# Summing low and high shares in the same PSUM columns: three matmuls of 129, 128 and 129 columns in place of two of 257 and 129

## The chip, the cores and the metric

The kernel runs on one core of a Trainium2 chip. The metric is the time of one execution on the device in microseconds (us), as the median of several runs. One execution is recorded by the hardware profiler; all rows below come from it.

## The reference

The input is x (3327 tokens of 128 values) and an adjacency matrix adj (3327 x 3327, about 1% ones, ones on the diagonal). One layer is computed:

```python
f = layernorm(x)
att = softmax(where(adj > 0, cosine(f @ Wk.T, f @ Wq.T), -9e15), axis=1)
prop = att @ f                                # a row without neighbours keeps f
x = x + 0.5 * prop + 0.5 * f
z = layernorm(x)
x = x + sum over the top 2 of 64 experts of gate * (relu(z @ W1 + b1) @ W2 + b2)
```

All in float32. The kernel keeps that accuracy on TensorE's 16-bit path by splitting values into a high and a low fp16 part.

## The kernel before, in words

Tokens are padded to 3328 = 26 tiles of 128. **Setup** (0 to about 62 us) makes f, its two fp16 parts and the transposed, normalised q and k. The tile `fx` holds for every token 257 values: the low part of f (128), the high part (128) and a one. **Attention** goes over 13 blocks of two query tiles. In a block, step k of 13 handles two key tiles: TensorE adds mask and scores into one of three PSUM score banks (lines 618 and 621, ten matmuls), ScalarE takes the exponential twice, as fp32 `p32` and as fp16 `phi` (lines 848 and 849), VectorE subtracts them to get the low part `plo` (line 1004, `low`), and TensorE accumulates exponentials times `fx` (`accumulate`, lines 639 and 641). TensorE runs `scores` two steps ahead of `accumulate`. The accumulator `acc[odd]` of a block has four groups to fill per step, for two key tiles times two query tiles i. For each, the high exponentials meet all 257 columns, and the low exponentials the last 129 (high part and one). So columns 0 to 127 hold the low part's share, 128 to 255 the high part's, and 256 the sum of the exponentials. Each `mm` comes with its own weight load of the 128 x 128 stationary tile. The two query tiles have a PSUM bank each, so two accumulators take four of the eight banks; three are for the scores and one for the routing.

**Routing** of block e runs inside block e + 1, spread over its steps k (`route_step` of VectorE, ScalarE and TensorE, written out by hand in each engine's own order). On VectorE: at k = 0 the denominators (lines 1025 to 1028); at k = 2, once GpSimd has the residual ready (`u_s`), v = low share / denominator + residual (line 1039); at k = 3 x = high share / denominator + v (line 1045) and its bn_stats (1052); at k = 4 bn_aggr (1058); at k = 6, after GpSimd's second norm (`r2_s` and `pstep_s`), the normalised rows (1064); at k = 7 and 8 TensorE transposes them and makes logits; at k = 9 to 12 VectorE finds choices, gates and row positions. VectorE also converts the next block's adjacency to a mask, in four pieces at k = 1, 5, 7 and 8 (line 943).

GpSimd's order in a block is: residual (lines 475, 481, 484; the last two wait for the guard values of line 1026), the four indirect scatters of the previous block's routed rows (line 508), the second norm (489, 491, waiting for line 1058), the payload (495, then 500 after line 1064). In the last block the order differs: the scatters come last, eight of them.

After the last block the routing of that block runs alone. The expert stage and the final sum follow; they use the same PSUM banks under the names `hp`, `yp`, `cbp` and `b2p`. The middle ten or so blocks are a hardware loop of two blocks per turn on each engine. `stay_awake` issues matmuls without a use while TensorE would be idle.

Of the kernel before, what the change touches and what calls it, by code (L numbers as in the profile page):

```python
# [22 lines left out]
N_TOK, D, HID, N_EXP = 3327, 128, 256, 64  # L23
P = 128
# [15 lines left out]
FXC = 2 * D + 1  # L40
# [6 lines left out]
def gnn_moe_program(nc, x_in, adj_in, wqk_in, wr_in, br_in, w1_in, w2_in, b2_in, out):  # L47
    fp32, bf16, fp16 = mybir.dt.float32, mybir.dt.bfloat16, mybir.dt.float16
    i32, u32 = mybir.dt.int32, mybir.dt.uint32
    ALU, ACT, AX = mybir.AluOpType, mybir.ActivationFunctionType, mybir.AxisListType  # L50
    ds = bass.ds

    with ExitStack() as ctx:
        def sb(name, shape, dt):
            return ctx.enter_context(nc.sbuf_tensor(name, shape, dt))

        def sem(name):
            return ctx.enter_context(nc.semaphore(name))


        x_sb = sb("x_sb", [P, TILES, D], fp32)
        fx = sb("fx", [P, TILES, FXC], fp16)
# [42 lines left out]
        phi = sb("phi", [P, 3, 512], fp16)  # L105
        plo = sb("plo", [P, 3, 512], fp16)
# [4 lines left out]
        id16 = sb("id16", [P, P], fp16)  # L111
# [17 lines left out]
        guard = sb("guard", [P, 2], fp32)  # L129
        den = sb("den", [P, 2, 2], fp32)  # L130
        g_sb = sb("g_sb", [P, 3, 2, D], fp32)
        v_sb = sb("v_sb", [P, 2, D], fp32)
        st2 = sb("st2", [P, 2, 6], fp32)
        mv2 = sb("mv2", [P, 2, 2], fp32)
        ve2 = sb("ve2", [P, 2], fp32)
# [40 lines left out]
        yt = scratch("yt", YT_ROWS, D)  # L176


        score = [ctx.enter_context(nc.psum_tensor(f"score{i}", [P, 512], fp32)) for i in range(3)]
        acc = [ctx.enter_context(nc.psum_tensor(f"acc{i}", [P, 2, 512], fp32)) for i in range(2)]  # L180
        route = ctx.enter_context(nc.psum_tensor("route", [P, 512], fp32))

        ftp = [score[0], score[1]]
        qkp = [acc[0][:, 0, :], acc[0][:, 1, :]]
        qtp = [acc[1][:, c, :].bitcast(fp16).rearrange("p (u q n) -> p u q n", u=2, q=4) for c in range(2)]

        xtp = [score[0], score[1]]
        hp = [[acc[0][:, 0, :], acc[0][:, 1, :]], [acc[1][:, 0, :], acc[1][:, 1, :]]]
        yp = [score[2], route]

        cbp = [score[0], score[1]]
        b2p = [acc[c // 2][:, c % 2, :] for c in range(4)]


        x_in_s = [sem(f"x_loaded{c}") for c in range(len(X_CHUNKS))]
# [10 lines left out]
        bn_s = sem("x_row_stats")  # L206
        hi_s = sem("high_parts_made")
        half_s = sem("first_choice_added")
        v_s = sem("low_share_added")
        st2_s = sem("x1_row_stats")  # L210
        tix_s = sem("choices_found")
        lgb_s = sem("logits_biased")
# [66 lines left out]
        def slot(b_odd, k):  # L279
            return (k + b_odd) % 3  # L280
# [12 lines left out]
        def at_once(eng):  # L293
            eng.wait_ge(const_s, 1)
# [257 lines left out]
        def _(pe):  # L552
            mm = nc.tensor.matmul
# [4 lines left out]
            def stay_awake(bank, lhs, rhs, n):  # L558
                for _ in range(n):
                    mm(bank, lhs, rhs, start=True, stop=True)  # L560
# [64 lines left out]
            def accumulate(b, odd, k):  # L625
                p = b * PAIRS + k
                r = slot(odd, k)
                if k == 0 and not (isinstance(b, int) and b < 2):
                    pe.wait_ge(accread_s, b - 1)
                if isinstance(b, int) and b == 0:  # L630
                    pe.wait_ge(fx_s, k + 1)
                    if k == 0:
                        pe.wait_ge(qn_s, PAIRS)
                pe.wait_ge(lo_s, p + 1)
                for j in range(2):
                    t = 2 * k + j
                    for i in range(2):
                        w = slice(256 * j + P * i, 256 * j + P * i + P)
                        mm(acc[odd][:, i, 0:FXC], phi[:, r, w], fx[:, t, :],  # L639
                           start=(t == 0), stop=False, skip_group_check=True)  # L640
                        last = mm(acc[odd][:, i, D:FXC], plo[:, r, w], fx[:, t, D:FXC],  # L641
                                  start=False, stop=(t == TILES - 1), skip_group_check=True)
                last.then_inc(pv_s, 1)

# [41 lines left out]
            def body(b, odd, routed=True, ahead=True):  # L686
                for k in range(PAIRS):
                    if routed:
                        route_step(b - 1, 1 - odd, k)
                    if k + 2 < PAIRS:  # L690
                        scores(b, odd, k + 2)
                    elif ahead:
                        scores(b + 1, 1 - odd, k + 2 - PAIRS)
                    accumulate(b, odd, k)
# [5 lines left out]
                    body(it * 2 + u, u)  # L700
            body(BLOCKS - 1, 0, ahead=False)
            pe.wait_ge(accread_s, BLOCKS - 1)
            idle = acc[1][:, 0, 0:2 * P], id16[:, :], fx[:, 0, 0:2 * P]
            stay_awake(*idle, 40)
            for k in range(PAIRS):
                route_step(BLOCKS - 1, 0, k)
# [3 lines left out]
            for n, c in enumerate((csum[:, :], c_all[:, 0, 0, :], c_all[:, 0, 1, :])):  # L710
                last = mm(score[0][:, 0:N_EXP], ones[:, :], c, start=(n == 0), stop=(n == 2))
# [4 lines left out]
            for c in range(2):  # L716
                last = mm(score[1][0:1, P * c:P * c + P], tv[:, c:c + 1], id32[:, :], start=True, stop=True)
# [60 lines left out]
            for m in range(BLOCKS):  # L778
# [5 lines left out]
                for t in range(2):  # L784
                    last = mm(b2p[m % 4][:, P * t:P * t + P], combt[:, m % 2, t, :], b2[:, :], start=True, stop=True)
# [136 lines left out]
        def _(dve):  # L922
            V = nc.vector
# [3 lines left out]
            def link(ins):  # L927
                count[0] += 1
                ins.then_inc(chain_s, 1)
                dve.wait_ge(chain_s, count[1] + count[0])  # L930
# [15 lines left out]
            def row_moments(m):  # L946
                for c, (t0, _) in enumerate(X_CHUNKS):
                    if t0 == 2 * m:
                        dve.wait_ge(x_in_s[c], 16)
                for t in (2 * m, 2 * m + 1):  # L950
                    V.bn_stats(stats[:, t, :], x_sb[:, t, :]).then_inc(bn_s, 1)
                dve.wait_ge(bn_s, 2 * m + 2)
                for t in (2 * m, 2 * m + 1):
                    last = V.bn_aggr(moments[:, t, :], stats[:, t, :])
                last.then_inc(stats_s, 1)
# [63 lines left out]
            def route_step(e, odd, k, last_block=False):  # L1019
                a = acc[odd]  # L1020
                tiles = ds(e * 2, 2)
                if k == 0:
                    dve.wait_ge(pv_s, e * PAIRS + (PAIRS + 3))

                    link(V.tensor_scalar(den[:, 0, :], a[:, :, 2 * D], 0.0, 0.5, ALU.is_le, ALU.mult))
                    V.tensor_scalar(guard[:, :], den[:, 0, :], 0.5, None, ALU.add).then_inc(den_s, 1)  # L1026
                    link(V.tensor_scalar(den[:, 1, :], a[:, :, 2 * D], 1e-30, 2.0, ALU.max, ALU.mult))
                    link(V.reciprocal(den[:, 0, :], den[:, 1, :]))
                if k == 2 and last_block:
                    dve.wait_ge(pstep_s, e * 4 + 2)  # L1030
                    dve.wait_ge(den_s, e + 1)
                    for t in range(2):
                        last = V.scalar_tensor_tensor(g_sb[:, 2, t, :], g_sb[:, 0, t, :], guard[:, t:t + 1],
                                                      x_sb[:, 2 * e + t, :], ALU.mult, ALU.add)
                    last.then_inc(u_s, 1)
                if k == 2:
                    dve.wait_ge(u_s, e + 1)
                    for t in range(2):
                        last = V.scalar_tensor_tensor(v_sb[:, t, :], a[:, t, 0:D], den[:, 0, t:t + 1],
                                                      g_sb[:, 2, t, :], ALU.mult, ALU.add)  # L1040
                    last.then_inc(v_s, 1)
                if k == 3:
                    dve.wait_ge(v_s, e + 1)
                    for t in range(2):
                        last = V.scalar_tensor_tensor(x_sb[:, ds(e * 2 + t, 1), :].rearrange("p o d -> p (o d)"),
                                                      a[:, t, D:2 * D], den[:, 0, t:t + 1],
                                                      v_sb[:, t, :], ALU.mult, ALU.add)
                    last.then_inc(accread_s, 1)
                    at_once(dve)
                    dve.wait_ge(accread_s, e + 1)  # L1050
                    for t in range(2):
                        last = V.bn_stats(st2[:, t, :], x_sb[:, ds(e * 2 + t, 1), :])
                    last.then_inc(st2_s, 1)
                if k == 4:
                    at_once(dve)
                    dve.wait_ge(st2_s, e + 1)
                    for t in range(2):
                        last = V.bn_aggr(mv2[:, t, :], st2[:, t, :])
                    last.then_inc(mv_s, 1)
                if k == 6:  # L1060
                    dve.wait_ge(r2_s, e + 1)
                    dve.wait_ge(pstep_s, e * 4 + 4)
                    for t in range(2):
                        last = V.tensor_scalar(pay[:, odd, t, 0, 0:D],
                                               x_sb[:, ds(e * 2 + t, 1), :],
                                               mv2[:, t, 0:1], r2[:, t:t + 1], ALU.subtract, ALU.mult)
                    last.then_inc(z_s, 1)
                if k == 9:
# [5 lines left out]
                    for t in range(2):  # L1074
                        last = V.max(top[:, t, :], lg[:, t, :])
                    link(last)
                    V.tensor_tensor(gap[:, :], top[:, :, 1], top[:, :, 0], ALU.subtract)
                    for t in range(2):
                        last = V.max_index(tix[:, t, :], top[:, t, :], lg[:, t, :])
# [47 lines left out]
            start = count[0]  # L1127
# [90 lines left out]
            for c in range(2):  # L1218
                last = V.memset(y_sb[c][96:P, TILES - 1, :], 0.0)
# [58 lines left out]
```

## Time and profile before

| what | value |
|---|---|
| median of 3 runs | 549.94 us (547.5 to 550.8) |
| the profiled execution's own time | 550.21 us |
| its span, first to last instruction | 548.4 us |
| TensorE busy, matmuls and loads | 481.8 us (88%) and 416.8 us (76%), 4631 each |
| VectorE busy | 423.7 us (77%), 1193 instructions |
| ScalarE busy | 339.9 us (62%) |
| GpSimd busy | 281.5 us (51%) |
| granted TensorE clock, mean | 0.977 |

Busy times are unions of an engine's instructions. Matmuls are pipelined and each row of one contains its way through the array, so the distance between two starts tells the pace, not the duration. In the profile's rows L1004 is line 1004 of the kernel, PE is TensorE, PEld its weight loads, DVE VectorE, ACT ScalarE, POOL GpSimd; "x2" after a form says that two such instructions were merged into one row. "big" in a row is the large buffer that holds q, k, the raw adjacency and the masks.

### The profile page before, as it was taken

The page shows a single profiled execution, that of the slowest core. Times are in us where ns is not written, and L with a number is a line of the kernel's source. Part 1 is how long each engine was busy: PE and PEld are TensorE (multiplying, and loading weights), DVE is VectorE, ACT ScalarE, POOL GpSimd, SP SyncE. Part 2 cuts the span into 40 slices and gives each one's busy share as a digit, 9 for nine tenths or more (in the row PEclk, how much of TensorE's full clock was granted, in tenths as well). Part 3 has the DMA queues.
Part 4 walks back from the last instruction along what each step waited for, and adds up shares of the span by engine and source line. Part 5 has one row for each costly group of instructions (what it writes and reads, how often), then busy time and mean ns, then how long its engine had stood idle before and what let it go on. Part 6 is the DMA issues. An engine that isn't in the chain of part 4 may idle for free.

```text
span 548.4 us, 15637 instructions
## 1 busy us (share of the span) xinstructions
PE 481.8 (88%) x4631; PEld 416.8 (76%) x4631; DVE 423.7 (77%) x1193; ACT 339.9 (62%) x802; POOL 281.5 (51%) x345
## 2 busy tenths in 40 slices
PE   6765899999999999999999999978999999999970
PEld 4543799988888888878878788857888788888850
DVE  3896579988989889898988988864777667777626
ACT  3797676666566666666666666403777677777630
POOL 6896005436163351724517245152777777777740
PEclk9999799999999999999999999998999999999995
DMA  8990766574745638335263429413333333322129
GB/s 335 218 150 0 296 230 255 213 251 144 290 144 206 225 143 317 142 131 194 87 250 116 152 82 405 156 42 75 90 90 85 86 91 86 82 53 54 34 72 303
DMA packets 44554, 87.40 MB, mean 159 GB/s; under 512 B 6683, under 2 KB 36728, under 8 KB 39788
## 3 DMA queue, kind: packets, MB, share of 16 engines
q1 hardware_dynamic: 38668, 79.89, 45.1%
q0 software_dynamic: 5344, 6.91, 4.0%
q8 instruction: 16, 0.26, 0.2%
q10 hardware_dynamic: 512, 0.23, 0.1%
q14 instruction: 14, 0.11, 0.1%
HBM read 74.14 MB, written 16.96 MB: 166 GB/s over the span
## 4 chain that ended last, share of the span: by engine, by line
DVE 29%; PE 23%; issue 20%; POOL 17%; DMA 3%; DVEq 3%; SPq 2%; POOLq 1%; ACT 1%; ACTq 0%
PE acc L733 8%; POOL xs L508 7%; DVE plo L1004 6%; DVE big L943 5%; PE route L746 4%; PE score L746 3%; PE score L725 2%; POOL yt L541 2%; POOL w_sb L461 2%; PE score L621 2%; DVEq L322 2%; SPq L396 2%; DVE w_sb L978 1%; DVE w_sb L972 1%; POOL g_sb L481 1%
## 5 line engine op out<-in xcount | busy, mean ns | idle before, releaser
L848 ACT ACTIVATE p<-score 128x512 f32<-128x512 f32 x169 | 101.0, 597 | 102.3 <-PE score L621 89.8
L621 PE MATMUL score<-big 128*128 (+1 forms) x1014 | 159.4, 275 | 0.0
L639 PE MATMUL acc<-fx,phi 128*128 128x257 f16 x676 | 131.7, 275 | 10.3 <-DVE plo L1004 9.5
L541 POOL DMA_INDIRECT yt<-big x115 | 112.5, 978 | 44.2 <-ACT big L897 22.9
L1004 DVE TENSOR_TENSOR plo<-p,phi 128x512 f16<-128x512 f32 x169 | 120.5, 714 | 15.7 <-ACT phi L849 11.6
L641 PE MATMUL acc<-fx,plo 128*128 128x129 f16 x676 | 122.6, 220 | 0.0
L849 ACT ACTIVATE phi<-score 128x512 f16<-128x512 f32 x169 | 100.2, 593 | 0.0
L618 PE MATMUL score<-idm,big 128*128 128x128 bf16 x676 | 93.9, 221 | 0.0
L621 PEld LDWEIGHTS score<-big 128*128 128x128 f16 x1014 | 85.3, 99 | 4.5
L639 PEld LDWEIGHTS acc<-fx,phi 128*128 128x128 f16 x676 | 65.8, 97 | 29.9 <-DVE plo L1004 12.2
L481 POOL TENSOR_TENSOR g_sb<-g_sb,guard 128x256 f32<-128x256 f32 x12 | 7.3, 612 | 143.4 <-DVE guard L1026 143.4
L508 POOL DMA_INDIRECT xs<-pay,posi x52 | 70.3, 1352 | 15.2 <-issue 14.4
L733 PE MATMUL acc<-p 128*128 128x128 f32 x460 | 75.0, 286 | 0.3
L1184 DVE TENSOR_SCALAR p<-acc,p 128x128 f32<-128x128 f32 x115 | 40.2, 350 | 37.9 <-PE acc L733 31.2
L641 PEld LDWEIGHTS acc<-fx,plo 128*128 128x128 f16 x676 | 66.4, 98 | 1.2
L733 PEld LDWEIGHTS acc<-p 128*128 128x128 f32 x460 | 61.1, 193 | 6.8 <-issue 3.2
L618 PEld LDWEIGHTS score<-idm,big 128*128 128x128 bf16 x676 | 60.6, 100 | 6.0
L943 DVE TENSOR_SCALAR big<-big 128x1664 bf16<-128x1664 int32 x52 | 62.1, 1194 | 0.0
L890 ACT ACTIVATE p<-acc,p 128x128 f32<-128x128 f32 x115 | 42.2, 367 | 15.7 <-PE acc L733 12.8
L1178 DVE COPY p<-w_sb 128x258 f32 x115 | 39.9, 348 | 6.3 <-issue 2.0
L746 PE MATMUL route<-phi,p 128*128 128x128 f32 x228 | 35.5, 278 | 9.2 <-DVE phi L1190 7.7
L885 ACT ACTIVATE p<-score 128x128 f32<-128x128 f32 x115 | 31.0, 269 | 14.3 <-PE score L725 13.2
(136 smaller groups left out, 698.5 us busy)
## 6 DMA issues: line engine op xcount, KB each, us to landing
big<-adj_in SPq DMA_DIRECT2D x26, 1664.0 KB, 7.0
w_sb<-w_in SPq DMA_DIRECT2D x8, 1032.0 KB, 8.7
big<-xs SPq DMA_DIRECT2D x115, 65.0 KB, 1.9
xs<-padrow SPq DMA_DIRECT2D x1, 4160.0 KB, 30.2
big<-w_in SPq DMA_DIRECT2D x1, 3328.0 KB, 10.4
w_sb<-yt SPq DMA_DIRECT2D x4, 512.0 KB, 6.1
yt<-big POOLq DMA_INDIRECT x115, 2.2
big<-w_in SPq DMA_DIRECT2D x1, 1664.0 KB, 13.3
```

Of the source, the lines that this page charges most:

```text
L508: pool.indirect_dma_start(out=xs[:, :], out_offset=bass.IndirectOffsetOnAxis(ap=posi[:, odd, t, c:c + 1], axis=0), in_=pay[:, odd, t, c, : ...
L541: pool.indirect_dma_start(out=yt[:, :], out_offset=bass.IndirectOffsetOnAxis(ap=xg[:, c, D:D + 1].bitcast(i32), axis=0), in_=ys[:, c, :], ...
L618: mm(o[:, P * i:P * i + P], mask[odd][:, i, cols], idm[:, :], start=(j == 0 and i == 0), stop=False, skip_group_check=True)
L621: last = mm(o, qk[:, a, cols], qk[:, c, ds(b * 256, 256)], start=False, stop=(n == 2 and j == 1), skip_group_check=True)
L639: mm(acc[odd][:, i, 0:FXC], phi[:, r, w], fx[:, t, :], start=(t == 0), stop=False, skip_group_check=True)
L641: last = mm(acc[odd][:, i, D:FXC], plo[:, r, w], fx[:, t, D:FXC], start=False, stop=(t == TILES - 1), skip_group_check=True)
L733: last = mm(hp[c % 2][h][:, 0:P], w1s[:, c % 2, P * h:P * h + P], xt[:, c % 2, :], start=True, stop=True)
L746: last = mm(yp[c % 2][:, 0:D], ht[:, c % 2, h, :], w2s[:, c % 3, P * h:P * h + P], start=(h == 0), stop=(h == 1))
L848: A(p32[:, r, :], score[r][:, :], ACT.Exp)
L849: A(phi[:, r, :], score[r][:, :], ACT.Exp).then_inc(exp_s, 1)
L943: return V.tensor_scalar(mask[odd][:, s, cols], raw[:, s, cols], 0.0, 1.0, ALU.is_gt, ALU.subtract)
L1004: V.tensor_tensor(plo[:, r, :], p32[:, r, :], phi[:, r, :], ALU.subtract).then_inc(lo_s, 1)
```

## The change

The low and the high share of a tile are added into the same columns. Per group: high exponentials times (high part, one) into columns 0 to 128, high exponentials times low part into 0 to 127, low exponentials times (high part, one) into 0 to 128. The accumulator shrinks to 129 columns, so both query tiles lie in one bank, and only the block's first matmul carries the start flag. VectorE reads the sum once: the instruction of line 1039 and its semaphore go, and what stood at k = 3 and 4 is done at k = 2 and 3. The freed banks are named `spare` and `score[3]`; the score ring keeps its three buffers.

```diff
-        score = [ctx.enter_context(nc.psum_tensor(f"score{i}", [P, 512], fp32)) for i in range(3)]
-        acc = [ctx.enter_context(nc.psum_tensor(f"acc{i}", [P, 2, 512], fp32)) for i in range(2)]
+        score = [ctx.enter_context(nc.psum_tensor(f"score{i}", [P, 512], fp32)) for i in range(4)]
+        acc = [ctx.enter_context(nc.psum_tensor(f"acc{i}", [P, 2, 256], fp32)) for i in range(2)]
+        spare = ctx.enter_context(nc.psum_tensor("spare", [P, 512], fp32))
...
-        qkp = [acc[0][:, 0, :], acc[0][:, 1, :]]
-        qtp = [acc[1][:, c, :].bitcast(fp16).rearrange("p (u q n) -> p u q n", u=2, q=4) for c in range(2)]
+        accf = [a[:, :, :].rearrange("p i n -> p (i n)") for a in acc]
+        qkp = [accf[0], spare[:, :]]
+        qtp = [a.bitcast(fp16).rearrange("p (u q n) -> p u q n", u=2, q=4) for a in (accf[1], route[:, :])]
...
-        hp = [[acc[0][:, 0, :], acc[0][:, 1, :]], [acc[1][:, 0, :], acc[1][:, 1, :]]]
+        hp = [[accf[0], accf[1]], [spare[:, :], score[3][:, :]]]
...
-        b2p = [acc[c // 2][:, c % 2, :] for c in range(4)]
+        b2p = [accf[0], accf[1], spare[:, :], score[3][:, :]]
...
-                        mm(acc[odd][:, i, 0:FXC], phi[:, r, w], fx[:, t, :],
-                           start=(t == 0), stop=False, skip_group_check=True)
-                        last = mm(acc[odd][:, i, D:FXC], plo[:, r, w], fx[:, t, D:FXC],
+                        mm(acc[odd][:, i, 0:D + 1], phi[:, r, w], fx[:, t, D:FXC],
+                           start=(t == 0 and i == 0), stop=False, skip_group_check=True)
+                        mm(acc[odd][:, i, 0:D], phi[:, r, w], fx[:, t, 0:D],
+                           start=False, stop=False, skip_group_check=True)
+                        last = mm(acc[odd][:, i, 0:D + 1], plo[:, r, w], fx[:, t, D:FXC],
                                   start=False, stop=(t == TILES - 1), skip_group_check=True)
...
                 if k == 2:
                     dve.wait_ge(u_s, e + 1)
                     for t in range(2):
-                        last = V.scalar_tensor_tensor(v_sb[:, t, :], a[:, t, 0:D], den[:, 0, t:t + 1],
+                        last = V.scalar_tensor_tensor(x_sb[:, ds(e * 2 + t, 1), :].rearrange("p o d -> p (o d)"),
+                                                      a[:, t, 0:D], den[:, 0, t:t + 1],
                                                       g_sb[:, 2, t, :], ALU.mult, ALU.add)
-                    last.then_inc(v_s, 1)
-                if k == 3:
-                    dve.wait_ge(v_s, e + 1)
-                    for t in range(2):
-                        last = V.scalar_tensor_tensor(x_sb[:, ds(e * 2 + t, 1), :].rearrange("p o d -> p (o d)"),
-                                                      a[:, t, D:2 * D], den[:, 0, t:t + 1],
-                                                      v_sb[:, t, :], ALU.mult, ALU.add)
                     last.then_inc(accread_s, 1)
                     at_once(dve)
                     dve.wait_ge(accread_s, e + 1)
                     for t in range(2):
                         last = V.bn_stats(st2[:, t, :], x_sb[:, ds(e * 2 + t, 1), :])
                     last.then_inc(st2_s, 1)
-                if k == 4:
+                if k == 3:
                     at_once(dve)
                     dve.wait_ge(st2_s, e + 1)
```

The denominators are read from column D instead of 2 * D, and the matmuls of `stay_awake` write the same 256 columns of `acc[1]`.

## Rows read from the trace of the kernel before

**Rows 1.** Busy time by stretch: us, each engine's busy (instructions), granted clock, DMA share, GB/s.

```profile
82.00:102.00 20.00, 20.00 (x236) 18.47 (x234) 18.58 (x47) 13.36 (x26) 8.79 (x7) 1.00 0.76 285
103.00:333.00 230.00, 218.71 (x2448) 189.24 (x2446) 203.20 (x527) 145.03 (x280) 98.96 (x110) 1.00 0.49 180
```

**Rows 2.** Waits of VectorE and TensorE, 90 to 340 us: total, times, longest.

```profile
DVE pay L1064 <- POOL pay L495: 15.8, 11, 1.5
...
PE acc L639 <- DVE plo L1004: 8.4, 22, 0.7
```

**Rows 3.** Chain of waits, 190 to 250 us: start, us on the chain, what.

```profile
195.56 0.16 DVE den L1025
...
196.10 0.62 POOL g_sb L481
...
218.48 0.16 DVE den L1025
```

**Rows 4.** Timeline of VectorE, start of blocks 1, 2 and 12: start, duration, instruction.

```profile
81.54 0.16 DVE L1025 TENSOR_SCALAR den<-acc 128x2 f32<-128x2 f32 x1 [0.41 <-PE acc L641]
...
102.73 0.15 DVE L1025 TENSOR_SCALAR den<-acc 128x2 f32<-128x2 f32 x1
...
333.87 0.15 DVE L1025 TENSOR_SCALAR den<-acc 128x2 f32<-128x2 f32 x1
```

**Rows 5.** Timeline of VectorE, 195 to 207 us, steps k = 2 to 6.

```profile
199.25 0.60 DVE L1039 SCALAR_TENSOR_TENSOR v_sb<-acc,den,g_sb 128x128 f32<-128x128 f32 x2
199.77 0.68 DVE L1004 TENSOR_TENSOR plo<-p,phi 128x512 f16<-128x512 f32 x1
200.36 0.60 DVE L1045 SCALAR_TENSOR_TENSOR x_sb<-acc,den,v_sb 128x128 f32 x2
201.07 0.49 DVE L1052 BATCH_NORM_STATS2 st<-x_sb 128x6 f32 x2
201.47 0.68 DVE L1004 TENSOR_TENSOR plo<-p,phi 128x512 f16<-128x512 f32 x1
...
206.00 0.60 DVE L1064 TENSOR_SCALAR pay<-x_sb,mv,r 128x128 f32 x2 [1.50 <-POOL pay L495]
```

**Rows 6.** Timeline of VectorE and GpSimd after the last block.

```profile
355.78 0.61 DVE L1039 SCALAR_TENSOR_TENSOR v_sb<-acc,den,g_sb 128x128 f32<-128x128 f32 x2
356.43 0.61 DVE L1045 SCALAR_TENSOR_TENSOR x_sb<-acc,den,v_sb 128x128 f32<-128x128 f32 x2
...
370.73 0.97 POOL L508 DMA_INDIRECT xs<-pay,posi  x1 [0.30 <-issue]
```

**Rows 7.** Timeline of TensorE, 200.5 to 201.8 us, accumulation of one step.

```profile
200.94 0.27 PE L639 MATMUL acc<-fx,phi 128*128 128x257 f16 x1
...
201.44 0.27 PE L639 MATMUL acc<-fx,phi 128*128 128x257 f16 x1
201.55 0.22 PE L641 MATMUL acc<-fx,plo 128*128 128x129 f16 x1
201.61 0.28 PE L618 MATMUL score<-idm,big 128*128 128x128 bf16 x2
201.72 0.27 PE L621 MATMUL score<-big 128*128 x1
```

**Rows 8.** Timeline of TensorE in setup: eight transposes in a row.

```profile
41.58 0.61 PE L596 MATMUL acc<-id,w_sb 128*128 128x128 f16 x8
```

**Rows 9.** Weight loads by line, 90 to 340 us: busy, mean ns, idle before.

```profile
L641 PEld LDWEIGHTS acc<-fx,plo 128*128 128x128 f16 x568 | 55.8, 98 | 0.9
```

**Rows 10.** Timeline of GpSimd: one scatter of a steady block, one of block 12.

```profile
200.02 1.27 POOL L508 DMA_INDIRECT xs<-pay,posi  x1 [0.30 <-issue]
...
337.99 0.97 POOL L508 DMA_INDIRECT xs<-pay,posi  x1 [0.30 <-issue]
```

**Rows 11.** Timeline of VectorE beside the second of these scatters.

```profile
337.73 0.60 DVE L1045 SCALAR_TENSOR_TENSOR x_sb<-acc,den,v_sb 128x128 f32<-128x128 f32 x2
```

**Rows 12.** DMA queues on the page: the larger instruction queue (packets, MB, share).

```profile
q8 instruction: 16, 0.26, 0.2%
```

More of the change, by code:

```diff
@@ L131, in gnn_moe_program @@
         g_sb = sb("g_sb", [P, 3, 2, D], fp32)
-        v_sb = sb("v_sb", [P, 2, D], fp32)
         st2 = sb("st2", [P, 2, 6], fp32)
@@ L208, in gnn_moe_program @@
         half_s = sem("first_choice_added")
-        v_s = sem("low_share_added")
         st2_s = sem("x1_row_stats")
@@ L702, in _ @@
             pe.wait_ge(accread_s, BLOCKS - 1)
-            idle = acc[1][:, 0, 0:2 * P], id16[:, :], fx[:, 0, 0:2 * P]
+            idle = acc[1][:, 0, :], id16[:, :], fx[:, 0, 0:2 * P]
             stay_awake(*idle, 40)
@@ L1023, in route_step @@
                     dve.wait_ge(pv_s, e * PAIRS + (PAIRS + 3))
-                    link(V.tensor_scalar(den[:, 0, :], a[:, :, 2 * D], 0.0, 0.5, ALU.is_le, ALU.mult))
+                    link(V.tensor_scalar(den[:, 0, :], a[:, :, D], 0.0, 0.5, ALU.is_le, ALU.mult))
                     V.tensor_scalar(guard[:, :], den[:, 0, :], 0.5, None, ALU.add).then_inc(den_s, 1)
-                    link(V.tensor_scalar(den[:, 1, :], a[:, :, 2 * D], 1e-30, 2.0, ALU.max, ALU.mult))
+                    link(V.tensor_scalar(den[:, 1, :], a[:, :, D], 1e-30, 2.0, ALU.max, ALU.mult))
                     link(V.reciprocal(den[:, 0, :], den[:, 1, :]))
```

## The prediction

> **What bounds the kernel now.** I read the busy shares by stretch first. The stage that the change touches, the thirteen blocks of attention, runs from about 62 to 354 us; everything behind it (the experts) is untouched. From 103 to 333 us TensorE is busy 95% of the time and VectorE 88%, at a granted clock of 1.00, which is the 2.4 GHz level [rows 1]. Neither share names the bound, so I read the waits: over 250 us VectorE waits 15.8 us for GpSimd at line 1064, 11 times, and TensorE waits 8.4 us for VectorE's low parts (line 1004) [rows 2]. The chain of waits shows how these hang together. In a steady block VectorE reads the denominators (L1025) at 195.56; GpSimd's residual follows at 196.10; GpSimd then has four scatters and the second norm in its queue; VectorE's normalised rows (L1064) start when that is done, at 206.00; and from there VectorE works through to the next L1025 at 218.48 [rows 3, 5]. So one turn is 10.4 us of GpSimd and 12.5 us of VectorE, 22.9 us, and this is what repeats: from 102.73 to 333.87 there are ten blocks of 23.1 us each [rows 4]. TensorE is not far behind. In block 1 GpSimd has no scatters yet, TensorE is busy 20.00 of 20.00 us [rows 1], and the block takes 21.2 us (81.54 to 102.73) [rows 4]. That is TensorE's own work for a block, so it has 1.9 us to spare in each of the ten steady ones.
>
> **The change on VectorE.** It removes the two L1039 instructions, their semaphore and the wait on it, at step k = 2 of each of 13 blocks. The two start 0.26 us apart and the low part behind them starts 0.52 us after the first (199.25 to 199.77) [rows 5], so 0.52 us of VectorE's queue goes per block. They lie between 195.56 and 206.00, which is beside GpSimd's half of the turn, and at its end VectorE stands idle for 1.50 us [rows 5]. The cover holds: the idle time becomes about 2.0 us and the turn stays. If that cover were gone, the gain would be 0.52 us per block. I take zero for the ten steady blocks.
>
> The remaining read of the accumulator and bn_stats move from k = 3 to k = 2, and bn_aggr from k = 4 to k = 3. Who waits for them: GpSimd's L489, which stands behind the four scatters and so can't start earlier, and TensorE, two blocks later, which waits for the accumulator and is never held by it. What is queued behind them: the low part of k = 3. Its start moves from 199.77 by 0.19 (the wait for the rows just written: 200.36 to 201.07 is 0.71, where the pair alone takes 0.52) and by 0.40 (two bn_stats, 201.07 to 201.47), to about 200.36, and its end to 201.04 [rows 5]. TensorE now begins that step's accumulation at 200.94 [rows 7], so it would stand some 0.1 to 0.2 us there. It has 1.9 us to spare per block and waits for VectorE 22 times as it is [rows 2], so I take zero; the other end, the whole 0.6 us of the shift unabsorbed, is +0.6 us per block.
>
> In the last block nothing covers VectorE: after its matmuls a serial chain runs denominators, L1039, L1045, statistics, GpSimd's norm, the transposed rows, then eight scatters, the last at 370.73, and the experts' first loads behind them. There L1039 starts at 355.78 and L1045 at 356.43 [rows 6]. The whole 0.65 us goes: **-0.65 us**. Block 1 has a wait of VectorE too, but TensorE bounds it, so nothing is won there.
>
> **The change on TensorE.** Columns per group stay 386 (257 + 129 before, 129 + 128 + 129 after). What is added is 52 matmuls and 52 weight loads per block, 676 in all; no queue is passed and no DMA is moved. Price of one group now: the 257 columns take 0.11 us from start to start (201.44 to 201.55), the 129 columns 0.06 (201.55 to 201.61), and two of 128 columns take 0.11 together (201.61 to 201.72) [rows 7]. So short matmuls go at about 56 ns each, and a group goes from 166 to 168 ns: +2 ns, 0.1 us per block. It shows only where TensorE bounds, blocks 0 and 1: **+0.2 us**. The new matmul adds into columns written 129 columns earlier; the pair L639 and L641 does that today, at this pace.
>
> What the steady stage doesn't show is a long run of short matmuls, each with its own load: at most three stand in a row now, and the change makes twelve per step. A weight load lasts 98 ns [rows 9], longer than 56. Bounds: below, 0 (a split can't stream fewer columns); above, every short matmul waits for its own load, 3 x 98 = 294 ns per group. The nearest row is the setup's eight transposes in a row, each with a 128-column load: 0.61 us for eight, of which the last one's own length is 0.22, so seven steps of 56 ns [rows 8]. I take 56 from it. The Trainium skill (TensorE: Matmul & The Clock Gate, section Back-to-back issue gap) says that a stream of load and matmul pairs at 128 columns sustains about 81 ns per matmul, while an isolated one has 56. By that the group would take 243 ns instead of 168. By that rule the change is a clear loss; the eight transposes speak against it.
>
> The split of the PSUM banks changes nothing in time that I can find: each buffer of setup and experts still has a bank to itself.
>
> **GpSimd** executes nothing new, but its four scatters are on the turn. They last 1.27 us in a steady block (the second) and 0.97 where little runs on VectorE [rows 10]. Is it the kind of instruction that the change removes that slows them? The scatter of 0.97 at 337.99 ran beside the two L1045, started 337.73 [rows 10, 11], the same form as the removed ones. So these cost it nothing, and the slowing belongs to the low parts and the mask conversions, which stay. By the Trainium skill (SBUF — State Buffer, section Who interferes with whom) a VectorE instruction with at most one SBUF input outside the two-port modes does not contend with GpSimd; the removed one reads PSUM and SBUF, and the row agrees. The low part of k = 3 now lies wholly inside the second scatter, while the third loses some overlap: bounds -0.3 to +0.3 us per block, from the 0.30 between the two rows; I take zero, as one more and one less cancel.
>
> **Sum.** -0.65 + 0.2 = -0.45 us, against the profiled execution's 550.21: 549.8. The median of the runs is 549.94, 0.27 less; so 549.5.
>
> **Rivals.**
> (a) VectorE's time counts after all: if the wait at L1064 is not GpSimd's scatters but follows VectorE, the turn shortens by 0.52 us x 10, with the last block -5.9: 544.1. For it: VectorE's 88%. Against: the 1.50 us idle and L489 queued behind scatters. Chance 0.05.
> (b) GpSimd is relieved: the scatters lose part of their slowing, which is 0.30 us in the second one [rows 10]; at 0.3 per block -3 and the last block's 0.65, 546.3, at four times 0.3 -12.7, 537. It passes 1% from 0.5 us per block. Against it stands the scatter at 337.99. Chance 0.08, half of that beyond 1%.
> (c) The slower side: the weight loads bind in runs of twelve. It decides from 1.9 us / 52 = 37 ns per group, that is short matmuls at 68 ns instead of 56. If each added load shows 98 - 56 = 42 ns, TensorE gets 676 x 44 = 29.7 us more, 19 are absorbed in ten blocks, +10.7 less the tail's 0.65: 560; if all three of a group show it, 86.5 - 19: 617. By the rate of the Trainium skill's page named above it would be 676 x 77 - 19 = +33, about 582. For it: 98 is more than 56. Against: [rows 8]. Chance 0.09.
> (d) The later low part of k = 3 is not absorbed: +0.6 x 10, 555.5. Against: the waits that TensorE has already [rows 2] would only become shorter. Chance 0.05, half beyond 1%.
> (e) TensorE's loop body grows by 22% (234 to 286 matmuls per block) and no longer stays where it is held. The instruction queue moved 16 packets in the whole run [rows 12], so today five turns bring few new ones. Each of five turns would pay a fetch; it has no row of its own, and at one to two lengths of a 0.97 us scatter [rows 10], the nearest row of a queue being fed, it is +5 to +10. Chance 0.03.
> That the change doesn't do what it says is no rival: the two instructions are gone from every block.
>
> **Numbers.** The forecast has 0.70. Its own spread is +-0.3 us x 10 from the scatters and about 1.5 us from run to run. The range reaches to part of (b) and (d): 545.5 to 553.5. One per cent, 5.5 us, is about what a measurement can tell from no change. Faster by over 1%: 0.05 + 0.04 = 0.09; slower: 0.09 + 0.03 + 0.02 = 0.14; within: 0.77.
>
> **What would show it.** Right: L1064 still waits for GpSimd, about 2.0 us in a steady block; L1025 to L1025 stays at 23.1 us; the new matmul's rows start 56 ns apart; block 1 stays at 21.2 to 21.4; in the last block L1045's successor starts 0.65 us earlier after L1025. Wrong: short matmuls at 68 ns or more and TensorE without waits, (c); scatters shorter than before, (b); the wait at L1064 gone, (a); instruction packets during 150 to 330 us, (e).

## The result and the profile after

The changed kernel takes 546.65 us (median of 19 runs, 544.31 to 548.58) against 549.52 us (19 runs, 547.5 to 550.8) of the kernel before; the ratio is 0.9949, with a 95% interval of 0.9935 to 0.9963. So it is 0.5% faster, clear of noise, and inside the 1% that I called the same. The forecast was 549.5, with a range of 545.5 to 553.5: the time lies in it, but the gain is 2.9 us where 0.45 was summed up. Of the places where time was gained, only the tail's 0.65 us is where I had put it; the rest of the gain fell into the range by its width.

Where it went is seen from the starts of VectorE's first denominator read (L1025 before, L1027 after). These are lines of VectorE's timeline in the changed kernel (start, duration, instruction):

```profile
102.59 0.15 DVE L1027 TENSOR_SCALAR den<-acc 128x2 f32<-128x2 f32 x1
...
331.13 0.15 DVE L1027 TENSOR_SCALAR den<-acc 128x2 f32<-128x2 f32 x1
...
351.28 0.15 DVE L1027 TENSOR_SCALAR den<-acc 128x2 f32<-128x2 f32 x1
```

Against [rows 4] the ten steady blocks take 228.54 instead of 231.14 us, 22.85 instead of 23.11 each: **-2.6 us**. The last block takes 20.15 instead of 20.61: -0.46. The serial chain after it, from denominators to normalised rows, takes 4.29 instead of 4.94 us: -0.65. The normalised rows, before and after:

```profile
359.42 0.60 DVE L1064 TENSOR_SCALAR pay<-x_sb,mv,r 128x128 f32<-128x128 f32 x2 [1.44 <-POOL pay L495]
...
355.57 0.60 DVE L1060 TENSOR_SCALAR pay<-x_sb,mv,r 128x128 f32<-128x128 f32 x2 [1.44 <-POOL pay L495]
```

From there to the experts' last weight copy both traces take the same within 0.1 us. With the 0.14 us by which block 2 starts earlier, these make 3.85 us less in the profiled executions. Their spans, 548.4 and 545.8, differ by only 2.6, because the last scattered row took 3.45 us to land at the end of this execution and 2.11 in the other's; no instruction around it changed.

Inside one steady block, these are GpSimd's and VectorE's timelines of the changed kernel (the bracket is idle time before, and what ended it):

```profile
194.51 0.61 POOL L481 TENSOR_TENSOR g_sb<-g_sb,guard 128x256 f32<-128x256 f32 x1 [11.13 <-DVE guard L1028]
...
198.43 0.97 POOL L508 DMA_INDIRECT xs<-pay,posi  x1 [0.30 <-issue]
199.70 1.32 POOL L508 DMA_INDIRECT xs<-pay,posi  x1 [0.30 <-DVE mv L1054]
201.32 1.18 POOL L508 DMA_INDIRECT xs<-pay,posi  x1 [0.30 <-issue]
202.53 0.64 POOL L489 TENSOR_SCALAR ve<-mv 128x2 f32<-128x2 f32 x1
```

```profile
193.99 0.15 DVE L1027 TENSOR_SCALAR den<-acc 128x2 f32<-128x2 f32 x1
...
197.66 0.59 DVE L1041 SCALAR_TENSOR_TENSOR x_sb<-acc,den,g_sb 128x128 f32 x2
198.36 0.49 DVE L1048 BATCH_NORM_STATS2 st<-x_sb 128x6 f32 x2
198.77 0.67 DVE L1006 TENSOR_TENSOR plo<-p,phi 128x512 f16<-128x512 f32 x1
199.36 0.24 DVE L1054 BATCH_NORM_AGGREGATE mv<-st 128x2 f32<-128x6 f32 x2
199.52 0.66 DVE L1006 TENSOR_TENSOR plo<-p,phi 128x512 f16<-128x512 f32 x1
200.70 0.69 DVE L1006 TENSOR_TENSOR plo<-p,phi 128x512 f16<-128x512 f32 x1 [0.52 <-ACT phi L851]
201.31 1.07 DVE L945 TENSOR_SCALAR big<-big 128x1664 bf16<-128x1664 int32 x1
202.40 0.69 DVE L1006 TENSOR_TENSOR plo<-p,phi 128x512 f16<-128x512 f32 x1
204.17 0.60 DVE L1060 TENSOR_SCALAR pay<-x_sb,mv,r 128x128 f32 x2 [1.08 <-POOL pay L495]
```

VectorE still waits for GpSimd (1.08 us at L1060). From the denominators to L1060 it takes 10.18 us, before 10.44 [rows 3, 5]; the other half of the turn stays at 12.5 to 13.0. So the steady gain is GpSimd's. This is the end of its part of the turn in the kernel before:

```profile
201.59 1.40 POOL L508 DMA_INDIRECT xs<-pay,posi  x1 [0.30 <-issue]
203.29 1.44 POOL L508 DMA_INDIRECT xs<-pay,posi  x1 [0.30 <-issue]
204.75 0.26 POOL L489 TENSOR_SCALAR ve<-mv 128x2 f32<-128x2 f32 x1
```

The first scatter takes 1.70 us in both kernels. The second fell from 1.27 us [rows 10] to 0.97, the third from 1.40 to 1.32, the fourth from 1.44 to 1.18, together 0.64 us. The norm behind them gave 0.38 of it back: L489 now starts beside the low part of 202.40 and takes 0.64 us instead of 0.26. What is left is the 0.26 us of the turn. The saved 0.52 us of VectorE is visible too, as a wait for ScalarE's exponential at 200.70.

TensorE's accumulation in the changed kernel:

```profile
199.68 0.22 PE L639 MATMUL acc<-fx,phi 128*128 128x129 f16 x1
199.74 0.22 PE L641 MATMUL acc<-fx,phi 128*128 128x128 f16 x1
199.79 0.22 PE L643 MATMUL acc<-fx,plo 128*128 128x129 f16 x1
199.85 0.22 PE L639 MATMUL acc<-fx,phi 128*128 128x129 f16 x1
```

The median distances over the ten steady blocks are 56, 56 and 60 ns, so a group takes 172 ns instead of 166. Twelve short matmuls in a row, each with its own weight load, keep this pace; the 81 ns that I had quoted from the Trainium skill (TensorE: Matmul & The Clock Gate, section Back-to-back issue gap) don't show up in these rows. Block 1, where TensorE is busy throughout, went from 21.20 to 21.58 us; the split alone, below, gives only 0.14 of this.

### The profile page after: what moved, and what is told of

Same layout as the page of the kernel before. It is cut to its first block, busy times and chain, and to the rows that moved or that the text cites. A ratio compares the mean times of both kernels' runs of the same rounds, so it can differ in the third digit from the quotient of the medians.

```text
span 545.8 us, 16963 instructions
## 1 busy us (share of the span) xinstructions
PE 484.3 (89%) x5307; PEld 429.6 (79%) x5307; DVE 419.0 (77%) x1167; ACT 338.7 (62%) x802; POOL 275.3 (50%) x345
## 4 chain that ended last, share of the span: by engine, by line
PE 33%; DVE 29%; issue 15%; POOL 11%; DMA 4%; DVEq 3%; ACT 2%; SPq 2%; POOLq 0%; ACTq 0%
DVE plo L1006 7%; PE score L621 5%; DVE big L945 5%; PE acc L735 4%; PE route L748 4%; PE score L748 4%; POOL xs L508 3%; PE spare L735 2%; PE score L727 2%; POOL yt L541 2%; PE acc L639 2%; POOL w_sb L461 2%; PE acc L643 2%; PE score L618 2%; PE acc L641 2%
## 5 line engine op out<-in xcount | busy, mean ns | idle before, releaser
L639 PE MATMUL acc<-fx,phi 128*128 128x129 f16 x676 | 125.1, 220 | 8.8 <-DVE plo L1006 8.3
L643 PE MATMUL acc<-fx,plo 128*128 128x129 f16 x676 | 125.3, 223 | 0.0
L641 PE MATMUL acc<-fx,phi 128*128 128x128 f16 x676 | 124.8, 220 | 0.0
L639 PEld LDWEIGHTS acc<-fx,phi 128*128 128x128 f16 x676 | 66.7, 99 | 23.2 <-DVE plo L1006 13.3
L508 POOL DMA_INDIRECT xs<-pay,posi x52 | 64.0, 1231 | 15.1 <-issue 11.3
L641 PEld LDWEIGHTS acc<-fx,phi 128*128 128x128 f16 x676 | 65.6, 97 | 1.1
L1180 DVE TENSOR_SCALAR p<-score,p 128x128 f32<-128x128 f32 x57 | 19.9, 350 | 25.7 <-PE acc L735 15.1
L748 PEld LDWEIGHTS route<-phi,p 128*128 128x128 f32 x228 | 30.0, 192 | 10.4 <-DVE phi L1186 9.1
```

The lines of the kernel that those rows point to most:

```text
L508: pool.indirect_dma_start(out=xs[:, :], out_offset=bass.IndirectOffsetOnAxis(ap=posi[:, odd, t, c:c + 1], axis=0), in_=pay[:, odd, t, c, : ...
L639: mm(acc[odd][:, i, 0:D + 1], phi[:, r, w], fx[:, t, D:FXC], start=(t == 0 and i == 0), stop=False, skip_group_check=True)
L641: mm(acc[odd][:, i, 0:D], phi[:, r, w], fx[:, t, 0:D], start=False, stop=False, skip_group_check=True)
L643: last = mm(acc[odd][:, i, 0:D + 1], plo[:, r, w], fx[:, t, D:FXC], start=False, stop=(t == TILES - 1), skip_group_check=True)
L748: last = mm(yp[c % 2][:, 0:D], ht[:, c % 2, h, :], w2s[:, c % 3, P * h:P * h + P], start=(h == 0), stop=(h == 1))
```

## The experiments

Two theories for the 2.6 us of the steady blocks. **Start**: a scatter is held by the instruction that VectorE runs at the moment when it starts, if that is a low part (two inputs in SBUF) or a mask conversion; the change moved the starts against each other. **Work**: VectorE has 0.52 us less to do beside the scatters, and so GpSimd is relieved.

**TensorE's part alone.**

```diff
-                        mm(acc[odd][:, i, 0:FXC], phi[:, r, w], fx[:, t, :],
+                        mm(acc[odd][:, i, D:FXC], phi[:, r, w], fx[:, t, D:FXC],
                            start=(t == 0), stop=False, skip_group_check=True)
+                        mm(acc[odd][:, i, 0:D], phi[:, r, w], fx[:, t, 0:D],
+                           start=False, stop=False, skip_group_check=True)
```

> The kernel before with TensorE's part alone: three matmuls of 129, 128 and 129 columns, but the low share still in columns of its own and VectorE's work unchanged. Theory 1 (GpSimd's scatters set the turn, TensorE has 1.9 us to spare per block): 172 instead of 166 ns per group, 0.3 us per block, seen only in blocks 0 and 1; steady blocks stay at 23.1 us and the time is +0.3 to +1 us (549.8 to 550.5). Rival (TensorE's extra time is passed on): 0.3 x 13 = +4 us, 553.5. If the third step of a group still takes 60 ns here, the shared columns and bank have no part in it.

Measured: 549.52 us, ratio 1.0003 (0.9988 to 1.0017). Steady blocks 23.13, block 1 21.34 (0.14 more than before), the steps of a group 56, 56, 60 ns. The split costs the whole nothing that can be measured, TensorE has the room for it in the steady blocks, and the 60 ns has nothing to do with shared columns or a shared bank.

**VectorE's part alone.** TensorE as before; the two reads become one of the high share, and the low share is left out of the sum.

```diff
-                        last = V.scalar_tensor_tensor(v_sb[:, t, :], a[:, t, 0:D], den[:, 0, t:t + 1],
+                        last = V.scalar_tensor_tensor(x_sb[:, ds(e * 2 + t, 1), :].rearrange("p o d -> p (o d)"),
+                                                      a[:, t, D:2 * D], den[:, 0, t:t + 1],
                                                       g_sb[:, 2, t, :], ALU.mult, ALU.add)
...
-                if k == 4:
+                if k == 3:
```

> The kernel before with VectorE's part alone: TensorE as before, VectorE reads the high share once, the low share is left out of the sum; order of steps as in the changed kernel. Theory 1 (where the scatters start against VectorE's low parts decides): the second scatter drops from 1.27 to 0.97 us, L1025 to L1064's successor from 10.43 to about 10.2, steady blocks 22.85, and the whole gains as much as the full change or up to 1 us more: 545.5 to 546.7. Rival (the gain needs TensorE's new order): 549.

Measured: 549.17 us, ratio 1.0000 (0.9982 to 1.0017): no gain, against my expectation. The tail is 0.65 us shorter here too (4.29 us), which is less than this interval can tell. In its trace the second scatter did fall to 0.97, and the third to 1.31. The fourth gave it back. GpSimd, then VectorE, in a steady block:

```profile
200.08 0.97 POOL L508 DMA_INDIRECT xs<-pay,posi  x1 [0.30 <-issue]
201.35 1.31 POOL L508 DMA_INDIRECT xs<-pay,posi  x1 [0.30 <-DVE mv L1052]
202.96 1.83 POOL L508 DMA_INDIRECT xs<-pay,posi  x1 [0.30 <-issue]
...
202.93 1.02 DVE L943 TENSOR_SCALAR big<-big 128x1664 bf16<-128x1664 int32 x1
```

The conversion starts at 202.93 and ends at 203.95; the scatter that starts 0.03 us after the conversion ends 0.84 us after the conversion's end. In the kernel before, the fourth scatter started 0.42 us into the same conversion, took 1.44 us, and ended 0.84 us after the conversion's end as well. So both kernels have the same turn within 0.05 us: whatever the earlier scatters save, the fourth waits for the conversion. In the full change it doesn't. There the conversion starts 14 to 26 ns ahead of the scatter in all ten steady blocks, and the scatter takes 1.18 us; here it starts 31 to 46 ns ahead, and the scatter takes 1.82 us or more in nine of ten blocks. In the tenth, at 31 ns, it took 1.18, and that block comes from the denominators to the normalised rows in 10.16 us instead of 10.43. What shifted the conversion is TensorE's slower group: it delays the exponential for which the low part ahead of the conversion waits. The conversion starts 7.30 us after the denominators where a group takes 166 ns (here and in the kernel before), and 7.32 where it takes 172 (the full change and the split alone). So in this order of steps the gain of the steady blocks needs both parts of the change, and about 20 ns. That these 20 ns decide is argued from the blocks of two traces; no run moves the conversion alone.

Block 1 took 21.56 us here, nearly the changed kernel's 21.58, though TensorE's matmuls are those of before. There the low part of k = 3 ends 5.37 us after the denominators instead of 4.79, and TensorE's accumulation of that step starts 0.10 us later. At the end of block 1 VectorE goes from its own work into the next denominators without a wait [rows 4], and gets there 0.36 us later than before; how the rest of the 0.36 comes about is not worked out.

**Statistics put back to k = 3 and 4 in the changed kernel.**

```diff
                     last.then_inc(accread_s, 1)
+                if k == 3:
                     at_once(dve)
...
-                if k == 3:
+                if k == 4:
```

> The changed kernel with bn_stats put back to k = 3 and bn_aggr to k = 4; the two instructions stay removed. Theory 1 (a scatter is held only by the VectorE instruction that runs when it starts, if that is a low part or a conversion): the second scatter starts again beside the low part of k = 3 and lasts 1.25 to 1.3 us; the steady block goes back by some 0.2 to 0.3 us, time 548 to 549.5. Rival 2 (GpSimd is relieved because VectorE has 0.52 us less to do beside it): scatters and time as in the changed kernel, 546.7.

Measured: 545.42 us, ratio 0.9934 (0.9910 to 0.9958); steady blocks 22.68. The scatters, with the low parts that stand beside the second:

```profile
198.09 1.27 POOL L508 DMA_INDIRECT xs<-pay,posi  x1 [0.30 <-issue]
199.66 0.97 POOL L508 DMA_INDIRECT xs<-pay,posi  x1 [0.30 <-issue]
200.93 1.18 POOL L508 DMA_INDIRECT xs<-pay,posi  x1 [0.30 <-issue]
...
197.84 0.68 DVE L1006 TENSOR_TENSOR plo<-p,phi 128x512 f16<-128x512 f32 x1
198.44 0.47 DVE L1049 BATCH_NORM_STATS2 st<-x_sb 128x6 f32 x2
198.84 0.67 DVE L1006 TENSOR_TENSOR plo<-p,phi 128x512 f16<-128x512 f32 x1
199.43 0.24 DVE L1055 BATCH_NORM_AGGREGATE mv<-st 128x2 f32<-128x6 f32 x2
```

The second scatter starts beside the low part of 197.84 and is back at 1.27, as Start says and Work doesn't; VectorE's work is that of the changed kernel. My time was wrong by the sign: I had followed only that scatter. Starting later, the third now begins after the low parts and the statistics are done, and takes 0.97 instead of 1.32. That cancels the second's loss, and L489 behind the scatters takes 0.55 us instead of 0.64. Start explains it; I hadn't worked it through.

**Nothing removed, only moved.** The kernel before, with both pairs at k = 2 and bn_stats at k = 3.

```diff
                     last.then_inc(v_s, 1)
-                if k == 3:
+                    at_once(dve)
                     dve.wait_ge(v_s, e + 1)
...
                     last.then_inc(accread_s, 1)
+                if k == 3:
                     at_once(dve)
```

> The kernel before with nothing removed: both pairs of scalar_tensor_tensor at k = 2, bn_stats at k = 3, bn_aggr at k = 4. Theory 1 (start of the scatter decides): the second scatter starts beside the pair and lasts 0.97, the third beside bn_stats or the end of a low part, 1.0 to 1.2; the steady block falls by 0.3 to 0.9 us, time 541 to 547, though VectorE's work is the same. Rival 2 (less VectorE work relieves GpSimd): no change, 549.5, or slower because the low part of k = 3 is later by 0.65 us.

Measured: 546.94 us, ratio 0.9956 (0.9942 to 0.9969). GpSimd and VectorE:

```profile
198.38 0.97 POOL L508 DMA_INDIRECT xs<-pay,posi  x1 [0.30 <-issue]
199.65 0.97 POOL L508 DMA_INDIRECT xs<-pay,posi  x1 [0.30 <-issue]
200.92 1.50 POOL L508 DMA_INDIRECT xs<-pay,posi  x1 [0.30 <-DVE mv L1059]
...
198.44 0.61 DVE L1045 SCALAR_TENSOR_TENSOR x_sb<-acc,den,v_sb 128x128 f32 x2 [0.23 <-DVE v_sb L1039]
...
199.56 0.48 DVE L1053 BATCH_NORM_STATS2 st<-x_sb 128x6 f32 x2
...
200.71 0.66 DVE L1004 TENSOR_TENSOR plo<-p,phi 128x512 f16<-128x512 f32 x1
201.28 1.02 DVE L943 TENSOR_SCALAR big<-big 128x1664 bf16<-128x1664 int32 x1
```

The second scatter starts next to the wait before L1045, the third next to bn_stats, and both take 0.97. Steady blocks are 22.76 us, shorter than the changed kernel's, with all of the work that the change removes. Together with the second experiment this speaks against Work: the same work, only moved, gives the gain, and less work without TensorE's part doesn't. Start as I had put it falls short in one place. The fourth scatter starts beside a low part with 0.45 us left, which by the other rows costs about 0.31, and takes 0.53 more than 0.97. The other 0.2 fits the conversion that starts 0.36 us into it. So a low part that starts during a scatter costs nothing, but a conversion that does costs about 0.2 us. The tail takes 5.00 us, as nothing was removed there, and block 1 21.58: the moved steps alone lengthen it as much as the whole change does.

**The middle matmul left out** of the changed kernel (so the product with the low part is missing).

```diff
-                        mm(acc[odd][:, i, 0:D], phi[:, r, w], fx[:, t, 0:D],
-                           start=False, stop=False, skip_group_check=True)
```

> The changed kernel without the middle matmul (high exponentials times low part is left out): 676 matmuls fewer than the change, 128 columns less per group, 2.9 us less TensorE work per block. Theory 1 (TensorE has slack in steady blocks): blocks 0 and 1 about 3 us shorter each, steady blocks stay within 0.3 us of 22.85, time 538 to 542. Rival (TensorE bounds the steady blocks): 13 x 2.9 = 38 us less, 509.

Measured: 544.70 us, ratio 0.9914 (0.9887 to 0.9942). Steady blocks 22.86, the changed kernel's 22.85, with 2.9 us less of TensorE work in each. TensorE does not bound them. I had expected 538 to 542, counting about 3 us each for blocks 0 and 1. Block 1 became only 0.3 us shorter (21.29), as VectorE, which reaches its end without a wait, is right behind TensorE there. Block 0 and the setup together became 2.2 us shorter; how much of that is block 0 can't be told, as this stretch differs by up to 1.8 us among the traces of the other kernels. The conversion starts 0.24 us earlier here, the fourth scatter starts 0.25 us into it and takes 1.61, L489 behind it 0.26 instead of 0.64, and L1058 comes 10.22 us after the denominators instead of 10.18.

**The scatters taken off the turn.** GpSimd does the second norm and the token numbers first, then the scatters; nothing is left out. The same edit was made to both kernels.

```diff
                 residual(e, hurry)
-                if behind and not hurry:
-                    scatters(e - 1, 1 - odd)
                 second_norm(e, odd)
                 at_once(pool)
                 if again:
                     pool.wait_ge(scat_s[odd], (e - odd) * 32)
-                payload(e, odd)
+                tokens(e, odd)
+                if behind and not hurry:
+                    scatters(e - 1, 1 - odd)
+                payload(e, odd)
```

Here `tokens` is the first copy of `payload` (line 495), `payload` the rest.

> The changed kernel with GpSimd's second norm and the token numbers ahead of the four scatters in its queue; nothing left out. Theory 1 (the scatters are what the turn waits for): L1060's successor no longer waits about 1.1 us, it comes some 1 to 1.5 us earlier, and the steady block falls to what TensorE and VectorE need by themselves, 21.6 to 22.2 us instead of 22.85: 535 to 541. Rival (VectorE is the bound and the wait is only slack beside it): the wait moves elsewhere, 545 to 547.

> The kernel before with the same reordering on GpSimd. Theory 1: with the scatters off the turn the removed 0.52 us of VectorE and the 0.3 us more of TensorE are what is left between the two kernels. If VectorE bounds then, this is 0.52 us a block slower than the changed kernel with the same order (5 us in ten blocks); if TensorE bounds, it is up to 0.3 us a block faster (3 us). Steady block 21.4 to 22.4: 536 to 543. Rival (scatters set nothing): 549.5.

Measured: on the changed kernel 535.70 us, ratio 0.9751 (0.9727 to 0.9774), steady blocks 21.79; on the kernel before 545.37 us, ratio 0.9926 (0.9904 to 0.9948), steady blocks 22.54. The first was as expected; for the second I had expected 536 to 543 and steady blocks of 22.4 at most. So with this order the change is worth 9.7 us, not 2.9. The changed kernel with the new order, then the kernel before with it:

```profile
195.16 0.24 DVE L1056 BATCH_NORM_AGGREGATE mv<-st 128x2 f32<-128x6 f32 x2
195.56 0.49 POOL L489 TENSOR_SCALAR ve<-mv 128x2 f32<-128x2 f32 x1 [3.50 <-DVE mv L1056]
196.14 0.72 POOL L491 TENSOR_TENSOR r<-ve,m_half 128x2 f32<-128x2 f32 x1
...
198.80 0.60 DVE L1062 TENSOR_SCALAR pay<-x_sb,mv,r 128x128 f32 x2
```

```profile
199.38 1.46 POOL L489 TENSOR_SCALAR ve<-mv 128x2 f32<-128x2 f32 x1 [4.62 <-DVE mv L1060]
200.92 1.08 POOL L491 TENSOR_TENSOR r<-ve,m_half 128x2 f32<-128x2 f32 x1
201.97 0.18 POOL L494 COPY pay<-dest 128x4 int32 x1
```

In the first, L1062 has no wait left: it follows VectorE's own work. In the second GpSimd gets the statistics one step later (4.62 us idle against 3.50), and its norm falls beside a low part and the conversion, 1.46 + 1.08 us instead of 0.49 + 0.72; VectorE waits 0.78 us per block there. This wait is the 0.75 us per block between the two. The removed 0.52 us is no term of its own: in the changed kernel VectorE still waits 0.52 us for ScalarE ahead of the low part before the conversion, and it is through with its work ahead of the normalised rows 9.11 us after the denominators, in the kernel before, with the new order, 8.94. By these rows what counts is that the statistics reach GpSimd 1.1 us earlier, and that its norm then falls in a quieter place. Whether moving the steps without removing anything would do as well in this order is not tried.

**VectorE's part alone, with the new order** (as the second experiment, plus the edit above).

> VectorE's part alone (TensorE's two matmuls of 257 and 129 as before, the low share left out of the sum) with GpSimd's second norm ahead of the scatters. Theory 1 (with the scatters off the turn TensorE bounds the block, and the split costs it 6 ns per group, 52 groups): steady block 21.5 us against 21.79 with the split, time about 532 to 534. Rival (VectorE or the waits at k = 6 still bound it): 21.8, 535.7 as with the split.

Measured: 536.32 us, ratio 0.9767 (0.9744 to 0.9790), steady blocks 21.77 against 21.79 with the split. My expectation of 21.5 was wrong: even here the split costs TensorE nothing that counts. VectorE's part alone brings the whole gain in this order, within what these runs can tell.

## Why the prediction was right or wrong, step by step

- **The bound.** Right for the steady blocks. The turn of GpSimd and VectorE sets them; taking the scatters off it brings 1.1 us per block in the changed kernel, taking 2.9 us of matmuls away brings none. Rival (a) is out: L1060 still waits for GpSimd. Wrong was to take block 1's 21.2 us for TensorE's own work and TensorE for its only bound: with 2.9 us of matmuls less it still took 21.29, and VectorE ends it.
- **0.52 us of VectorE per steady block at zero.** Right: removed without TensorE's part it gave 1.0000, and the gain came without it when work was only moved. The idle time at the end was forecast at 2.0 us and measured 1.08. I had left out that the next low parts wait for ScalarE: the whole 0.52 us shows at 200.70. The idle time even shrank, from 1.50, by the 0.26 that GpSimd is earlier and by 0.16 that the last low part ends later.
- **-0.65 us in the tail.** Right: 4.94 to 4.29 us, and the same 4.29 in the first experiments that drop the pair (VectorE's part alone, late statistics), 4.94 and 5.00 in those that keep it (split alone, moved work).
- **TensorE's group at +2 ns.** The term was mis-sized: +6 ns. The split alone gives +0.14 us in block 1, where 0.1 was forecast. Nothing of it is passed on in steady blocks, except that it moves the conversion by some 20 ns. Rival (c) is out: 56 to 60 ns in runs of twelve.
- **The later low part of k = 3.** Its start was forecast 0.59 us later, and it is 0.58 later (4.78 us after the denominators instead of 4.20). In the steady blocks it is absorbed, as taken, and rival (d) is out. In block 1, where TensorE has nothing to spare, it is not: I had put the new order of VectorE's steps at nothing there, and it alone gives +0.36 to +0.38 us. With it block 1 takes 21.58, where I had given 21.2 to 21.4 as a sign.
- **GpSimd's scatters at zero, from bounds of -0.3 to +0.3.** This is the step that failed, at -0.26 us x 10: the scatters themselves lost 0.64 us per block, beyond my bound, and the norm behind them gained 0.38, which I had no term for. I weighed how much of each scatter overlaps a low part, one more against one less. What counts is what is left of the low part or conversion that is running when the scatter starts, and whether a conversion starts during it. The low part that now lies inside the second scatter starts 0.34 us into it and costs nothing; before, it ran for 0.43 us of the scatter's start and cost 0.30. Rival (b) named the sign that came, scatters shorter than before, and its 546.3 is near the measured time. I had judged it by the removed instructions, which cost a scatter nothing and whose going relieved nobody; the relief came from the moved starts. That the time lies in my range is luck as far as this term goes: it was put at zero and was the largest.
- **The last block** had no term and gave 0.46 us. The second of two small additions (L1108 before, L1104 after) starts within 0.01 us of GpSimd's copy L500 in both kernels. Before, the addition lasted longer, and the pair is one row of 0.66 us, with a copy of 0.40; in the changed kernel the pair takes 0.41 and the copy 0.46:

```profile
343.98 0.66 DVE L1108 TENSOR_TENSOR csum<-csum,c_all 128x64 bf16<-128x64 bf16 x2
```

```profile
341.31 0.41 DVE L1104 TENSOR_TENSOR csum<-csum,c_all 128x64 bf16<-128x64 bf16 x2
```

The rest of the 0.46 follows in the low part behind it, which before took 1.10 us beside GpSimd's next instruction and kept TensorE waiting for 0.39; in the changed kernel it took 0.77 and TensorE didn't wait. The split alone had the short form too (block of 20.14 us), the kernel with moved work the long one (20.62). That this is again a matter of who comes first is argued from these rows, not tried by itself.
- **Rival (e)**: no instruction packet came between 150 and 330 us in the changed kernel either; 18 packets in the run, two more than before [rows 12].

## What to carry to other kernels

Work removed ahead of a wait for another engine comes back as a longer wait: 0.52 us of VectorE became 0.52 us of waiting for ScalarE, with the scatters on the turn and off it. It paid in full only in the tail, where nothing covers VectorE; elsewhere what paid was that other steps came earlier. Look for what stands in its queue without being waited for: here four scatters ahead of two tiny instructions, worth 11 us to the changed kernel when swapped. And where two engines can hold each other up, judge a move by which instruction runs when the other starts, for every instruction of the chain and not only the first, and not by the sum of the overlap; a gain of this kind can hang on tens of nanoseconds, so look at whether every block shows it.

## What the runs showed of the hardware that I had not expected

A scatter of 0.97 us starting beside a low part (a subtraction of two SBUF tensors) ends later by what is left of that instruction less about 0.13 us: 0.43 left, +0.30; 0.56 left, +0.43. Beside a conversion the same: 0.60 left, +0.47. Beside scalar_tensor_tensor with one input in PSUM, bn_stats or a low part that starts 0.34 us later, it is 0.97. A conversion that starts during the scatter costs it about 0.2 us: +0.53 beside a low part with 0.45 left and a conversion 0.36 us later, where the low part alone accounts for 0.31. GpSimd's 128x2 norm instruction follows the same figures: 0.26 us alone, 0.64 beside a low part with 0.56 left. The Trainium skill (SBUF — State Buffer, section Who interferes with whom) has VectorE's second pair of ports shared with GpSimd, and in the two-port modes taken for a whole instruction by whoever comes first. The waits of a scatter that starts second agree with that, +0.47 us beside a conversion; whether the conversion runs in such a mode no run here shows. Where the scatter came first the rows differ from it: the conversion wasn't held for the scatter's length, it took 1.02 us as alone and cost the scatter about 0.2. The border between the two is narrow: started 14 to 26 ns ahead of the scatter, just behind a low part, the conversion lasted 1.07 us and the scatter 1.18; started 31 ns or more ahead, it held the scatter to 1.82 us in nine of ten blocks.
